# A transformer layer followed by a recurrent layer: transfers, the fifth mix and the gate reordered, end waits moved across the joint of the layers

**Trace summary.** One profiled execution on the slowest core, in us unless ns is written; L12 is line 12 of the kernel. 1 busy time (PEld: TensorE's weight loads), 2 busy tenths in 40 slices (PEclk: granted clock), 3 DMA queues, 4 the chain that ended last, 5 costly groups with the idle time before them and its releaser, 6 DMA issues.

```text
span 2110.4 us, 28769 instructions
## 1 busy us (share of the span) xinstructions
PE 1915.6 (91%) x11028; PEld 1308.7 (62%) x11028; DVE 1440.4 (68%) x2437; ACT 867.2 (41%) x2028; POOL 495.4 (23%) x239
## 2 busy tenths in 40 slices
PE   6789999999999999698999999999999999995667
PEld 4566666666666665565666757666666667654433
DVE  3466676766766733148877778779689788787782
ACT  3466666666667735122232332332432332321222
POOL 2233334333333322111212202211212112122100
PEclk9899999999999999899999999999999999998779
DMA  7000000100002012555463654654644535525221
GB/s 211 26 1 26 11 26 11 36 26 11 26 11 76 21 65 80 183 182 191 127 203 127 204 182 147 219 164 156 208 161 154 197 130 186 196 96 166 77 85 55
DMA packets 157536, 235.30 MB, mean 111 GB/s; under 512 B 25352, under 2 KB 73224, under 8 KB 157400
## 3 DMA queue, kind: packets, MB, share of 16 engines
q1 hardware_dynamic: 132024, 212.60, 30.6%
q10 hardware_dynamic: 25376, 20.86, 3.1%
HBM read 191.48 MB, written 41.96 MB: 111 GB/s over the span
## 4 chain that ended last, share of the span: by engine, by line
PE 41%; DVE 7%; issue 4%; DMA 2%; ACT 2%; POOL 2%; ACTq 1%; DVEq 0%; POOLq 0%; SPq 0%
PE b_f_bank L1782 9%; PE b_a_bank L1805 8%; PE b_f_bank L1772 7%; PE b_c_bank L1815 6%; DVE b_ring L2092 3%; PE b_c_bank L1805 3%; PE b_y_bank L1865 2%; DVE b_ring L2081 2%; PE b_a_bank L1838 1%; PE b_a_bank L1944 1%; DMA b_o<-b_o_all 1%; POOL b_mixed L1694 1%; DVE b_ring L2099 1%; DMA b_o_all<-b_osum 1%; PE b_f_bank L1880 1%
## 5 line engine op out<-in xcount | busy, mean ns | idle before, releaser
L409 POOL TENSOR_TENSOR a_prob<-a_prob,a_rowinv 128x1024 f32<-128x1024 f32 x128 | 242.2, 1893 | 505.2 <-DVE a_rowinv L864 505.1
L1096 ACT ACTIVATE a_prob<-a_score,a_low 128x256 f32<-128x256 f32 x512 | 253.6, 498 | 226.8 <-DVE a_low L856 226.8
L2092 DVE TENSOR_TENSOR_SCAN b_ring<-b_ws,b_ring 128x1028 f32<-128x1028 f32 x128 | 312.4, 2481 | 3.0
L1805 PE MATMUL b_a_bank<-b_mixed,b_shared 128*128 128x256 f32 x768 | 191.7, 411 | 53.7 <-issue 49.3
L1772 PE MATMUL b_f_bank<-k_hT_early,k_w_early 128*128 128x256 f32 x896 | 208.1, 386 | 4.1 <-DVE k_enc_early L2187 2.9
L1805 PEld LDWEIGHTS b_a_bank<-b_mixed,b_shared 128*128 128x128 f32 x768 | 159.1, 209 | 83.0 <-issue 56.5
L1782 PE MATMUL b_f_bank<-k_w_early 128*128 128x512 f32 x448 | 200.2, 597 | 0.0
L856 DVE CUSTOM_DVE_ANT_0 a_score<-a_score,a_fill 128x256 f32<-128x256 f32 x512 | 196.7, 449 | 4.8 <-DVE a_score L843 0.3
L1772 PEld LDWEIGHTS b_f_bank<-k_hT_early,k_w_early 128*128 128x128 f32 x896 | 168.3, 191 | 42.8 <-issue 21.9
L2081 DVE TENSOR_TENSOR b_ring<-b_ks,b_vs 128x2048 f32<-128x2048 f32 x64 | 182.2, 2847 | 16.7 <-issue 16.7
L1694 POOL TENSOR_TENSOR b_mixed<-b_mixed,b_xaT 128x1024 f32<-128x1024 f32 x40 | 114.1, 2868 | 331.1 <-DVE b_mixed L2109 331.1
(11 more groups left out here) (193 smaller groups left out, 2932.3 us busy)
## 6 DMA issues: line engine op xcount, KB each, us to landing
k_w_early<-in_w_dram SPq DMA_DIRECT2D x64, 1024.0 KB, 5.3
b_vs<-b_v_all SPq DMA_DIRECT2D x32, 512.0 KB, 4.7
b_shared<-in_Wv_dram SPq DMA_DIRECT2D x8, 1024.0 KB, 6.4
b_shared<-in_Wk_dram SPq DMA_DIRECT2D x8, 1024.0 KB, 5.1
b_shared<-in_Wg_dram SPq DMA_DIRECT2D x8, 1024.0 KB, 10.1
b_shared<-in_Wo_dram SPq DMA_DIRECT2D x8, 1024.0 KB, 6.0
b_shared<-in_Wfk_dram SPq DMA_DIRECT2D x8, 1024.0 KB, 5.2
b_shared<-in_Wfv_dram SPq DMA_DIRECT2D x8, 1024.0 KB, 5.2
```

Of the source, the lines that this page charges most:

```text
L409: nc.gpsimd.tensor_tensor(two, two, inv.to_broadcast([P, 2 * TT, SEQ]), ALU.mult)\
L1096: last = nc.scalar.activation(prob[:, slot, a * SEQ:(a + 1) * SEQ], score[:, j, a * SEQ:(a + 1) * SEQ], ACT.Exp, bias=low[:, head, a:a + 1 ...
L1805: last = nc.tensor.matmul(tile(name, k)[:, m * SEQ:(m + 1) * SEQ], w[:, c, (2 * k + m) * P:(2 * k + m + 1) * P], act[:, c, :], start=(c == ...
L2092: last = nc.vector.tensor_tensor_scan(x_, flat(ws[:, :, :]), x_, 0.0, ALU.mult, ALU.add)
```

**Timings so far.**

- median of 3 runs: 2117.05 us (2112.25 to 2120.79)
- profiled execution, span of the core: 2110.4 us
- TensorE busy: 1915.6 us, 91%
- VectorE busy: 1440.4 us, 68%
- ScalarE busy: 867.2 us, 41%
- GpSimd busy: 495.4 us, 23%
- mean granted TensorE clock: 0.959
- issues of Wg to landing, 1 MB each, median: 10.1 us

**Computes.**

```
xa = ln(x);  sx = shifted(xa) - xa
xxx = tanh((xa + sx * maa_x) @ maa_w1) -> 5 parts, each @ maa_w2[j]      # z = xa + sx * maa_x
xk, xw, xv, xr, xg = xa + sx * (maa_stack[j] + xxx[j])                    # mix 0 to 4
w = exp(-exp(time_decay + tanh(xw @ td_w1) @ td_w2))
r, k, v = xr @ Wr.T, xk @ Wk.T, xv @ Wv.T;   g = silu(xg @ Wg.T)         # gate from the fifth mix
scan over time, per head: out = r (u * k v + s);  s = k v + w * s
x1 = x + (groupnorm(out) * gn_w + gn_b) * g @ Wo.T                        # group norm: dev, var, then yn
xc = ln(x1);  return x1 + sigmoid(xr2 @ Wfr.T) * (square(relu(xk2 @ Wfk.T)) @ Wfv.T)
```

**Change tried.** In all rounds TensorE now computes the fifth mix ahead of the projection r, and in the rounds with a feed-forward stage the order gate 0, dev, gate 1, var replaces dev, gate 0, var, gate 1. GpSimd completes the fifth mix before it adds the scan output's bonus term. SyncE sends Wg, the state and the first v parts before it waits for the stored scan output. In the rounds without stage d, GpSimd computes the differences before the feed-forward sum, and VectorE computes z before scan step 3. The first layer's closing waits for a stored result and for two loads of feed-forward weights move to their first users in the second.

```diff
@@ attention_block, SyncE, end
-            sp.wait_ge(x3_out.sem, x3_out.at(0, 1))
-            for i in range(2):
-                sp.wait_ge(ring_in[i].sem, ring_in[i].at(1, 1))
@@ TILES["a"]
-            + [("v", "act")] * 2 + [("r", "act")] * 2 + [("mix4", "dve")] * 2
+            + [("v", "act")] * 2 + [("mix4", "dve")] * 2 + [("r", "act")] * 2
@@ SyncE, body
-                elif s is not None:
-                    sp.wait_ge(o_out.sem, o_out.at(s, 1))
-                    alone(sp)
-                    sp.dma_start(o[:, :, :], o_dram[s, :, :].rearrange("(c p) t -> p c t", p=P)).then_inc(o_in.sem, 16)
                 if a is not None:
+                    load_shared("Wg", (a, "v", 1))
                     sp.wait_ge(begun.sem, begun.at(a, 0))
...
                     load_part(a, 0)
                     load_part(a, 1)
-                    load_shared("Wg", (a, "v", 1))
+                if s is not None and s != LAST:
+                    sp.wait_ge(o_out.sem, o_out.at(s, 1))
+                    alone(sp)
+                    sp.dma_start(o[:, :, :], o_dram[s, :, :].rearrange("(c p) t -> p c t", p=P)).then_inc(o_in.sem, 16)
...
+                    if s == 0:
+                        sp.wait_ge(early_x3_out.sem, early_x3_out.at(0, 1))
@@ GpSimd, body
+                if a is not None and d is None:
+                    differences()
                 if f is not None:
                     pool.wait_ge(x2_in.sem, x2_in.at(f, 1))
...
+                        if a == 0:
+                            pool.wait_ge(early_x3_out.sem, early_x3_out.at(0, 1))
...
                 if a is not None:
-                    pool.wait_ge(*emptied(a, "xaT", 1))
-                    alone(pool)
-                    nc.gpsimd.tensor_tensor(sx[:, :, :], xaT[:, :, 0:SEQ], xaT[:, :, 1:SEQ + 1], ALU.subtract)\
-                        .then_inc(sx_made.sem, 1)
+                    if d is not None:
+                        differences()
                     for f_ in range(4):
                         add_xa(a, f_)
-                if a is not None and f is None:
+                if a is not None:
                     add_xa(a, 4)
                 if s is not None and s != LAST:
...
                     nc.gpsimd.tensor_tensor(o[:, :, :], o[:, :, :], bv[:, :, :], ALU.add).then_inc(o_made.sem, 1)
-                if a is not None and f is not None:
-                    add_xa(a, 4)
@@ TensorE
+                if f == 1 and n < 2:
+                    pe.wait_ge(early_ring_in[n].sem, early_ring_in[n].at(1, 1))
...
                 if a is not None:
+                    by_halves(a, "mix4", MIX_RANK, lambda rows, cg: maa_w2[rows, 1, cg * P:(cg + 1) * P],
+                              lambda rows: t1[rows, 1, :])
                     pe.wait_ge(mix_made.sem, mix_made.at(a, 4))
                     project_T(a, "r", W["Wr"], mixed[:, 1, :, :])
-                    by_halves(a, "mix4", MIX_RANK, lambda rows, cg: maa_w2[rows, 1, cg * P:(cg + 1) * P],
-                              lambda rows: t1[rows, 1, :])
...
-                if a is not None and f is None:
+                if a is not None:
                     gate((0,))
                 if s == LAST:
                     group_norm_last(s)
...
                 if a is not None:
-                    gate((0,) if f is not None else (1,))
+                    gate((1,))
...
                 if a is not None:
-                    if f is not None:
-                        gate((1,))
@@ VectorE, body
-                if s is not None:
+                if s is not None and d is not None:
                     step(s, 3)
                 if a is not None:
                     dve.wait_ge(sx_made.sem, sx_made.at(a, 1))
...
                     last.then_inc(z_made.sem, 1)
+                if s is not None and d is None:
+                    step(s, 3)
```

More of the change, by code:

```diff
@@ L1192, in _ @@
             run_iterations(act, iteration)
+        return ring_in, x3_out
 def vectors(T):
@@ L1208, in vectors_b, with recurrent_block @@
                    "ffn_maa_k", "ffn_maa_r", "ln3_s", "ln3_b"] + [f"stack{f}" for f in range(MIX)]
-def recurrent_block(nc, sems, T, keep, x2_dram, x3_dram, out_dram):
+def recurrent_block(nc, sems, T, keep, x2_dram, x3_dram, out_dram, early_ring_in, early_x3_out):
     with ExitStack() as ctx:
@@ L1698, in body, with differences @@
                 l, f, a, s, d = t.stages()
+                def differences():
+                    pool.wait_ge(*emptied(a, "xaT", 1))
+                    alone(pool)
+                    nc.gpsimd.tensor_tensor(sx[:, :, :], xaT[:, :, 0:SEQ], xaT[:, :, 1:SEQ + 1], ALU.subtract)\
+                        .then_inc(sx_made.sem, 1)
+                if a is not None and d is None:
+                    differences()
                 if f is not None:
@@ L2586, in two_layers @@
         keep = kept_tensors(nc, sems, T)
-        attention_block(nc, sems, T, keep, x2_dram, x3_dram)
-        recurrent_block(nc, sems, T, keep, x2_dram, x3_dram, out_dram)
+        early_ring_in, early_x3_out = attention_block(nc, sems, T, keep, x2_dram, x3_dram)
+        recurrent_block(nc, sems, T, keep, x2_dram, x3_dram, out_dram, early_ring_in, early_x3_out)
 _INPUTS = {"x": "x", "enc": "ctx_2048", "mask_self": "mask_1x1xSxS2_fc1", "mask_cross": "mask_Bx1xSxS2_ff1",
```

**Predicted.** TensorE was taken to bound the second layer, with short waits in each round. The terms 4 - 2 - 2 + 3 + 3 + 7 summed to 13 us gained, from 2117 to 2104 us, range 2091 to 2120.

**Effect.** Run time went up by 0.87%.

The changed kernel takes 2137.48 us (2135.93 to 2140.48, 4 runs) against 2116.9 us for the kernel before (2112.25 to 2120.79, 4 runs): ratio 1.0087, 95% interval 1.0071 to 1.0103. It is 0.9% slower. The profiled execution of the changed kernel has a span of 2138.7 us and a mean granted clock of 0.952; before it was 2110.4 us and 0.959. The two profiled executions are 28.3 us apart, the medians 20.6 us: the profiled one was the fastest of its four runs before and the slowest of its four after.

What follows compares the result with a forecast made beforehand.

Steps and rivals of the forecast that it cites:

- The five rounds with all stages or nearly all: Full rounds of the second layer: new waits at r and the bonus against Wg coming early; together 2 us slower.
- The bank wait: At r's second tile, whose bank VectorE reads late for the fifth mix: TensorE stands for some 3 us.
- losing case: r's bank wait also costs granted clock, each full round loses 4 us or more: 2128 us; slower overall had chance 0.08.
- The first round: First round of the second layer: no bank conflict of size, about 3 us gained.
- The last round with a feed-forward stage: Last second-layer round with feed-forward: no bank conflict of size, about 3 us gained.
- The joint of the layers: Where the two layers meet: TensorE idles 8.33 us, half of it was to go, 4 us gained.
- The order of z: Second round: z need not wait for a scan step, but VectorE idles for the differences; a loss of 2 us.
- The round without a feed-forward stage: The gate's 16.72 us wait goes, the scan output's store takes its place; 7 us gained.
- Wg sent early: In a full round the gate waits 3.58 us for Wg, issued late before; now it comes early.

**Why the prediction was wrong.**

The forecast was 2104 us, 13 us faster, with a range of 2091 to 2120; the changed kernel took 2137.48 us against 2116.9 us before, a ratio of 1.0087 (1.0071 to 1.0103).

**The main cause is that the second gate tile now stands ahead of the variance in the rounds with a feed-forward stage.** With var put back ahead of gate 1 and all else as changed, the kernel took 2116.9 us, ratio 0.9996 (0.9981 to 1.001). With gate 1 put ahead of var in the old kernel and nothing else changed, it took 2153.92 us, ratio 1.0158 (1.0123 to 1.0193). The chain behind it runs through three engines: TensorE's var, ScalarE's logarithm, table load and exponential, then its tanh of the gate, VectorE's reading of the gate bank, and only then TensorE's second bonus tile, which needs that bank. TensorE's program order puts the feed-forward work behind the bonus, so it idles until the chain is through. These rows of the changed kernel show the chain:

```profile
1388.59 1.89 PE L1835 MATMUL b_c_bank<-b_sq,k_mean_head 128*128 128x256 f32 x8
1390.51 1.27 ACT L2541 ACTIVATE b_sq<-b_c_bank,k_eps_col 128x512 f32<-128x512 f32 x2 [2.31 <-PE b_c_bank L1835]
1391.80 1.28 ACT L2544 ACT_TABLE_LOAD   x1
1393.09 1.06 ACT L2544 ACTIVATE b_sq<-b_sq 128x1024 f32<-128x1024 f32 x1
1394.05 1.07 ACT L2550 ACTIVATE b_gT<-b_a_bank 128x512 f32<-128x512 f32 x2
1394.67 1.28 DVE L2276 SCALAR_TENSOR_TENSOR b_gT<-b_gT,b_a_bank 128x512 f32<-128x512 f32 x2 [5.03 <-ACT b_gT L2550]
1395.41 2.07 PE L1835 MATMUL b_a_bank<-b_mixed,k_u_head 128*128 128x256 f32 x4 [4.07 <-DVE b_gT L2276]
```

From the start of var to the second bonus tile are 6.82 us (1388.59 to 1395.41), of which 4.07 are TensorE idle. With var ahead of gate 1 the stretch has nearly the same length, 6.90 us (1378.72 to 1385.62), but gate 1's 3.62 us run inside it and only 0.61 us are idle.

Undoing this order brings the changed kernel level with the kernel before and not 13 us ahead of it. So the rest of the change gains nothing on balance either. What takes up the 19 us or so that the transfers give is shown only in part, 6.6 us of it for the order of z.

Point by point, with the rounds of the second layer counted from 0; rounds 0 to 6 have a feed-forward stage, rounds 1 to 5 have both new waits (at projection r and at the bonus), and Wo is the projection that follows the bonus in each round from 1 on:

- **The five rounds with all stages or nearly all were put at 2 us slower together: this is the step that failed.** The prediction had three terms for such a round: about 3 us of new wait before projection r's second tile, for a bank that the fifth mix still holds; about 4 us instead of 0.62 before the second bonus tile; and the gate's 3.58 us wait for Wg, which goes. These make 2.8 us slower a round and 14 in five, but 2 was entered, with nothing named that would make up the difference, and the granted clock behind the waits had no term. Measured from Wo of round 1 to Wo of round 6 the five are 20.8 us longer (761.07 against 740.27), 3.4 to 4.6 us each. The waits themselves were read rightly (2.8 to 3.3 us at r, 4.07 before the bonus): from r to the bonus TensorE's waits add up to 37.8 us in these five, against 25.6 before, 12.2 more. The rest is mostly time at the low clock.
- **The clock loss does not go with the old wait; it comes back behind the new ones.** The kernel before loses some too, as in this row, where 16 gate matmuls behind the wait for Wg take 6.62 us and not 3.62:

```profile
1511.31 6.62 PE L1805 MATMUL b_a_bank<-b_mixed,b_shared 128*128 128x256 f32 x16 [3.97 <-issue]
```

Added up over the five rounds, the matmuls just behind the gate's waits took about 9 us more than at the full clock. In the changed kernel those of r's second tile took about 10 us more (5.41 us for the tile at 1371.25 us, granted clock 0.72 over 1371 to 1377 us), and those from the second bonus tile on about 8 us more, a loss that is new (four bonus matmuls 2.07 us against 1.13, granted clock 0.50 over 1395.4 to 1397.3 us). A mean of 0.72 is a mix of the levels 0.5 (1.2 GHz) and 1.0 (2.4 GHz). The Trainium skill, in "TensorE: Matmul & The Clock Gate", Part 1, describes the clock as gated between two levels, half rate when TensorE has been idle and full rate when it has been busy. The traces agree, with 2.07 us against 1.13 for the same four matmuls.

- **The bank wait was named as what could make the kernel slower, and it was the wrong suspect.** The prediction's losing case was that this wait costs granted clock and each full round 4 us or more, and it put the time at 2128 us; with 4 us in each of five rounds its own sum gives 2122. The loss per round came out about so, 3.4 to 4.6 us, but undoing the bank wait does not give it back. With the fifth mix put back behind r the wait was gone and the kernel took 2141.61 us (ratio 1.0124), no faster: the scan output's sum now held up dev for 3 us instead. With var ahead of gate 1 as well it took 2126.62 us against 2116.9 with the mix ahead of r. The bank wait covers time in which TensorE would stand anyway.
- **The first round was put at 3 us faster and became slower.** From the second layer's first matmuls to the feed-forward matmuls at its end it took 127.54 us against 122.16. Stage s is missing in it, so it has no variance; only the first step of the coming scan falls in it. The gate's wait of 3.66 us for Wg is gone, but the second bonus tile, which did not wait before, waits 4.46 us:

```profile
942.24 2.08 PE L1835 MATMUL b_a_bank<-b_mixed,k_u_head 128*128 128x256 f32 x4 [4.46 <-DVE b_gT L2276]
```

VectorE reads the gate bank late there, since it first stands 3.90 us for the v parts of that scan step: their store is sent beside Wg now (918.70 and 918.08 us), and their load is issued only at 926.89 us. With the old order of transfers in the changed kernel the bonus did not wait and the stretch took 122.96 us.

- **The last round with a feed-forward stage was put at 3 us faster.** Its stretch, from Wo of round 5 to Wo of round 6, is one of the five above and became 4.6 us longer (153.61 against 149.01 us). It has no wait for a bank at r, which is true, but the bonus waited 4.07 us as elsewhere and dev waited 5.50 us for the scan output:

```profile
1838.95 3.72 PE L1835 MATMUL b_c_bank<-b_o,k_dev_head 128*128 128x256 f32 x8 [5.50 <-POOL b_o L1734]
```

- **The joint of the layers was put at 4 us faster.** TensorE's idle time there fell by 6.24 us, from 8.33 to 2.09, and it is 2.1 us in every trace with the moved waits and 8.3 in both without. The direction was right and the size too small.
- **The order of z was put at 2 us slower.** VectorE idled 7.48 us for the differences, and from the end of round 0 to the decay projection of round 1 the changed kernel took 50.21 us against 42.08. With step 3 back ahead of z this stretch took 41.87 us and the median fell by 6.6 us. Right in direction, a third of the size.
- **The round without a feed-forward stage was put at 7 us faster.** From Wo of round 6 to Wo of this round it became 4.5 us shorter (143.26 against 147.78 us). The wait of 16.72 us for Wg is gone. In its place 8.13 us stand before dev, since the scan output comes no earlier, as was forecast, and 4.04 us before r's second tile, which the forecast did not count in this round.
- **Wg sent early.** That the transfers are a gain was right on balance: with the old order the changed kernel took 2154.83 us, ratio 1.0177, about 19 us more than with the new one.

The same order costs the old kernel more (about 33 us by the ratios) than the changed one (19 us), and the rows show where. With var first in the changed kernel, var waits 1.27 us for ScalarE's work on dev, so that gate 1 ahead of it moves var's start only 2.0 us further from dev's, in the mean of the five rounds; in the old kernel it is 3.8 us. And from the second bonus tile to Wo, where the low clock shows, the order adds 1.7 us a round in the changed kernel and 2.5 in the old one. Why the clock stays low for longer there is open. So is the spread of the first layer from one execution to the next, which is part of every difference between two whole traces: in six kernels with the same code up to there the second layer began between 846.7 and 852.8 us.

**What to carry to other kernels.**

When independent matmuls are moved ahead of a short one that feeds a long chain through other engines, the work is not lost but the cover is: put the head of the chain first and let the independent work run while the chain does. Add up the terms that were read from the rows before putting a smaller figure in their place. Before counting a removed wait as a gain, follow TensorE's order down to the next wait that another engine's chain ends, and ask what that chain starts from. And a wait that looks costly in the trace is worth only what the next wait behind it allows: removing the 3 us bank wait here gained nothing.

**What the runs showed of the hardware.**

Sending 1 MB of Wg earlier made its own landing shorter and that of several neighbours longer. By the page and the view of DMA issues, Wg landed in 10.1 us (median) before and 6.3 after; the stores of v, sent by ScalarE at that time, went from 2.9 to 7.2 us, the stores of the scan output from 2.5 to 5.6 us, and the scan output's load, sent behind two loads of v parts instead of ahead of them, from 3.9 to 6.9 us. The stores of r, which ran beside Wg before, became shorter, from 9.4 to 4.4 us. With the old order of transfers in the changed kernel the figures went back: 9.4 us for Wg, 2.9 for v, 2.6 and 3.9 for the scan output, 6.4 for r.

The Trainium skill, in "DMA: Bandwidth & Descriptors", section "Queues, rings and completion order", says that SyncE and ScalarE each own one row of rings on the same 16 DMA engines, and that each engine takes turns between rows packet by packet. The lengthening of ScalarE's stores while SyncE's Wg is in flight, 2.9 to 7.2 us, agrees with that.

Idle spells of about 3 to 4 us on TensorE were mostly, and not always, followed by matmuls at the lower granted clock. In the changed kernel 16 matmuls of 256 columns took 3.62 us without a wait ahead of them and between 5.36 and 6.78 us behind the waits of 2.8 to 3.3 us at r, but in the kernel with var ahead of gate 1 they took 3.72 us behind a wait of 2.83 us (1658.20 us, granted clock 1.00 over 1658 to 1662 us). The low clock can also come a little later: behind the bonus's wait of 4.07 us four matmuls took 1.13 us in one round (1244.01 us), and the eight feed-forward matmuls after them 5.29 us instead of 3.60. So one removed wait can be worth about twice its length, or just its length.
